# A blockwise delta-rule kernel: the triangular solve moved by one slot part, key projections ahead of score transposes, and the staging of new rows released by all steps at once

## The chip, the cores and the metric

The kernel runs on one core of one Trainium2 chip. Its engines are TensorE (PE in the profile, with its weight loads as PEld), VectorE (DVE), ScalarE (ACT), GpSimd (POOL) and SyncE (SP, which here only starts transfers). The metric is the device time of one launch in microseconds; lower is better.

## The reference

The reference is one transformer block over 32 sequences of 512 tokens and 256 features (8 heads of 32):

```python
q, k, v = silu(x @ Wq), silu(x @ Wk), silu(x @ Wv)
log_f = log_sigmoid(x @ Wf1 @ Wf2)
beta = sigmoid(x @ Wbeta) * 2.0
k = k / sqrt(sum(k * k) + EPS);  k_ = -beta * k
# per token two steps (decay, then write), state S is 32 x 32 per head:
S = exp(g) * S + a_t * (b_t @ S) + k_t * v_t
o = q_t @ S
y = o * sigmoid(x @ Wog1 @ Wog2);  y = rms_normalised_per_head(y) * norm_w
x = layernorm(x + y @ Wo)
x = layernorm(x + x @ W.T + b + x @ (up_aux @ lora_up @ lora_down @ down_aux).T)
```

The recurrence is computed in blocks of 8 tokens. Each token has two steps, so a block has 16 rows. Inside a block the rows depend on one another through a lower triangular 16 x 16 matrix for each head, whose inverse is found by forward substitution (the solve).

## The kernel before

**Groups and slots.** 16 tokens of each of the 32 sequences make a group of 512 tokens, and there are 32 groups. One iteration `j` of every engine's program has 8 slots. In each slot the state of one of 8 chunks of group `j` is advanced, and beside it stands a piece of dense work for other groups: group `j+1` is made ready (scores, solve), group `j+2` is projected and decayed, groups `j-1`, `j-2` and `j-3` are finished (output projection, layer norms, feed-forward, store). Each engine has its own hand-written program; a wait on a semaphore (`wait_ge`) is all that ties them. Engines run their programs strictly in the order written.

**The scan part of a slot.** PE runs `deltas()` (L741), `updates()` (L733) and `right_sides()` (L750). ACT copies the result of the second into `delta` (L869), the queries into `qs` (L890) and masks `wa_now` (L883). DVE does `update()` (outputs, L1110, and the transposed state change, L1118) and `turn_right_sides()` (L1126, and the transpose into `x_now`, L1129). POOL adds and decays the state (L476, L480). SP stages the operands of the next slot (`t_now`, `wa_now`, `uq_now`, `s_now`). PE's `deltas()` of a slot waits for `qs` of the slot before, hence for `x_now`.

**The dense part on PE by slot.** Slot 0: value projection of group `j+1`, half 0 (L591), scores of pair 0 (`pair(0)`, L725), half 1, scores of pair 1. Slot 1: gate, pair 2, the small projection, pair 3. Slot 2: `turn_scores` (16 transposes of the score matrices, L623, stage `nt`), then the key projections (L591, stage `k`). Slot 3: query projections, transposes, `beta` and `f`. Slot 4: feed-forward (L643). Slot 5: sums of squares (L614). Slot 6: output projection (L704). Slot 7: `turn` of the inverses (L715, stage `tt`).

**The solve.** ACT copies the transposed scores into `low` (L991). POOL fills `inv` with the identity (L490). DVE then runs 15 steps `p` of two operations each (L1167 a product, L1171 a sum into `inv`): steps 0 and 1 in slot 2, steps 2 to 8 in slot 3, steps 9 to 14 in slot 4. After them, still in slot 4, DVE bounds `dd` (L1234, "the floor"); ACT's logarithm of `dd` (L1032) waits for it. POOL's bias addition (L500, four operations on `h_row`) waits for step 8 of the solve, so that it stands in a stretch in which DVE is idle.

**Staging the new rows.** At the end of iteration `j` DVE writes the rows `u` (L1308) and `q` (L1311) of group `j+2` into `uqv`, behind `turn_part(7)`. It does so in two halves of the 16 sequence pairs, each over both feature halves: two `u` operations, one `q` operation, and the same again; `u_ready` and `q_ready` count 2 for a group. In iteration `j+1`, slot 0, SP stages the keys `w_a` and `inv` (L362, `stage_w`), then for each half waits for its `u` and `q` and issues `stage_uq` (L357: first into `uq_a`, then into the buffer that the profile calls `low`). Only behind these stand, in SP's order, `t_now`, `wa_now` and the rest of slot 0. `pair(0)` on PE reads `w_a` and `uq_a`, `pair(1)` the other two buffers (`inv` and `low` lend their storage).

**Banks.** `FILLS` is the order in which the dense stages take three PSUM banks in turn; PE's `claim` waits until the stage three places earlier in it has been read out. `nt` pieces 2 and 3 use the banks of the scores instead.

Of the kernel before, what the change touches and what calls it, by code (L numbers as in the profile page):

```python
# [7 lines left out]
ALU = mybir.AluOpType  # L8
# [66 lines left out]
def delta_block(nc, x, xt, wq, wk, wv, wf1, wf2, wbeta, wog1, wog2, norm_w, wo, ffn_wt, ffn_b,  # L75
# [30 lines left out]
    FILLS = [(s, i) for some in ("v", "gate", "small", "nt", "k", "q", "ht", ("beta", "f"), "ff", "yss", "kss", "wo", "tt")  # L106
# [9 lines left out]
    with ExitStack() as ctx:  # L116
# [119 lines left out]
        u_ready = signal("u_ready", 2)  # L236
        w_ready = signal("w_ready", 1)
        q_ready = signal("q_ready", 2)
# [104 lines left out]
        def _(sp):  # L343
# [26 lines left out]
            def iteration(j, c):  # L370
                for n in range(CH):
                    if n == 0 and there(j + 1):
                        sp.wait_ge(w_ready.handle, w_ready.at(j + 1, 1))
                        stage_w(0)
                        if there(j):
                            sp.wait_ge(inv_spread.handle, inv_spread.at(j, GB))
                        stage_w(1)
                        for k in range(2):
                            u_made = held(sp, first, u_ready.at(j + 1, k + 1))
                            q_made = held(sp, second, q_ready.at(j + 1, k + 1))  # L380
                            sp.wait_ge(u_ready.handle, u_made)
                            sp.wait_ge(q_ready.handle, q_made)
                            stage_uq(1 - c, k)
# [66 lines left out]
        def _(pool):  # L450
# [32 lines left out]
            def iteration(j, c):  # L483
                for n in range(3):
                    decay_part(j, c, n)
                if there(j + 1):
                    made = held(pool, until, a_filled.at(j + 1, NPAIR))
                    pool.wait_ge(set_up.handle, N_SET_UP)
                    pool.wait_ge(a_filled.handle, made)
                    pool.tensor_copy(inv[:, :, :, :], cf[:, C_EYE:C_EYE + ROWS * ROWS].rearrange(  # L490
                        "p (i j) -> p i j", i=ROWS).unsqueeze(2).to_broadcast([P, ROWS, HPH, ROWS])
                                     ).then_inc(inv_set.handle, 1)
                decay_part(j, c, 3)
# [40 lines left out]
        def _(pe):  # L534
# [132 lines left out]
            def dense2(j):  # L667
                if there(j + 1):
                    turn_scores(j)
                if there(j + 2):  # L670
                    for f in range(HF):
                        project(j, "k", 0, f)

# [188 lines left out]
        def _(act):  # L862
# [68 lines left out]
            def iteration(j, c):  # L931
# [53 lines left out]
                if next_one:  # L985
                    for k in range(4):
# [6 lines left out]
                if front:  # L993
                    for f in range(HF):
                        act.wait_ge(filled["k"].handle, filled["k"].at(j + 2, f + 1))
                        act.activation(k_col[:, f, :], bank("k", f)[:, :], ACT.Silu).then_inc(drained["k"].handle, 1)
# [83 lines left out]
        def _(dve):  # L1080
# [93 lines left out]
            def iteration(j, c):  # L1174
# [39 lines left out]
                if next_one:  # L1214
# [4 lines left out]
                    dve.wait_ge(inv_set.handle, inv_set.at(j + 1, 1))  # L1219
                    dve.wait_ge(drained["nt"].handle, drained["nt"].at(j + 1, 4 * GB))  # L1220
                    solve(j + 1, 0, 2)
# [3 lines left out]
                if next_one:  # L1225
                    solve(j + 1, 2, 9)
# [3 lines left out]
                if next_one:  # L1230
                    solve(j + 1, 9, ROWS - 1)
                if front:
                    dve.wait_ge(drained["f"].handle, drained["f"].at(j + 2, HF))
                    dve.tensor_scalar(dd[:, :, :, 1:SLOTS], dd[:, :, :, 1:SLOTS], MAX_FALL, None,  # L1234
                                      ALU.min).then_inc(e_floored.handle, 1)

# [58 lines left out]
                if front:  # L1295
                    dve.wait_ge(ep_ready.handle, ep_ready.at(j + 2, 1))
                    dve.wait_ge(kb_ready.handle, kb_ready.at(j + 2, 1))
                    if there(j):
                        dve.wait_ge(first_in.handle, first_in.at(j, 32 * CH))
                    dve.wait_ge(drained["q"].handle, drained["q"].at(j + 2, HF))  # L1300
                    rows = uqv[c][:, :, 0:HF * UQ].rearrange("p q (x r) -> p x q r", r=RQ)
                    keys = kb_col[:, :, :].rearrange("p f (b q t) -> p (f b) q t", b=GB, t=TB)
                    asked = q_col[:, :, :].rearrange("p f (b q t) -> p (f b) q t", b=GB, t=TB)
# [62 lines left out]
```

## Time and profile before

| | |
|---|---|
| time, median of 3 runs | 2457.52 us (2456.09 to 2467.03) |
| the profiled execution's own time | 2467.03 us |
| its span | 2465.2 us |
| granted TensorE clock, mean | 0.967 |
| PE busy | 2101.8 us, 85% |
| DVE busy | 1755.7 us, 71% |
| ACT busy | 1595.4 us, 65% |
| POOL busy | 871.1 us, 35% |

The profile is of one execution. Busy shares are averages over slots that have different limits. A row of the timeline names the start of a run of like instructions, how long the run took, and in brackets how long the engine had been idle before it and what it had waited for; "issue" is a wait for nothing that the profile shows. Many engine operations of this kernel overlap by some 0.05 to 0.1 us where they follow one another.

### The profile page before, as it was taken

How to read it: one execution, taken by the hardware profiler on the slowest of the kernel's cores; microseconds unless marked ns; L12 is line 12 of the kernel's file. 1: busy time of each engine (PE TensorE's matmuls, PEld its weight loads, DVE VectorE, ACT ScalarE, POOL GpSimd, SP SyncE). 2: the span in 40 equal slices, each digit the busy share in tenths (PEclk: the TensorE clock that was granted, in tenths of full speed). 3: DMA queues.
4: the chain of work that ended last, by engine and by line, in shares of the span. 5: the costliest groups of instructions: out<-in, count | busy, mean ns of one | idle time of the engine just before them, and what ended most of it. 6: DMA issues, size and time to landing. Idle time of an engine off the chain costs nothing.

```text
span 2465.2 us, 191716 instructions
## 1 busy us (share of the span) xinstructions
PE 2101.8 (85%) x85960; PEld 1583.9 (64%) x85960; DVE 1755.7 (71%) x4196; ACT 1595.4 (65%) x3016; POOL 871.1 (35%) x837
## 2 busy tenths in 40 slices
PE   5778888888888888898888898888889888898784
PEld 2456566666666666666666666666666666666573
DVE  2577477887777788777778777777877777787633
ACT  3556476666767766676666666766667676666544
POOL 1133233333333433334333433333343333333330
PEclk8989899999999999999999999999999999999987
DMA  3243344433444443344444334444434444433431
GB/s 102 83 120 105 93 139 143 135 116 118 134 134 141 143 135 106 120 135 141 143 131 136 105 123 141 135 143 133 128 108 131 136 139 143 134 114 119 120 112 39
DMA packets 558366, 305.46 MB, mean 124 GB/s; under 512 B 417186, under 2 KB 517152, under 8 KB 558240
## 3 DMA queue, kind: packets, MB, share of 16 engines
q1 hardware_dynamic: 558240, 304.19, 41.5%
q14 instruction: 97, 0.79, 0.1%
q8 instruction: 29, 0.48, 0.1%
HBM read 35.66 MB, written 16.78 MB: 21 GB/s over the span
## 4 chain that ended last, share of the span: by engine, by line
PE 50%; DVE 29%; issue 15%; ACT 5%; DMA 0%; DVEq 0%; SPq 0%; ACTq 0%
PE bank L591 12%; PE bank L725 7%; PE bank L750 7%; PE wide L733 7%; PE wide L741 4%; DVE dd L1252 4%; DVE inv L1171 3%; DVE uq_a L1167 3%; DVE change L1118 3%; PE bank L664 3%; PE bank L623 2%; DVE k_col L1271 2%; DVE w_col L1282 2%; ACT t_t L899 2%; PE bank L608 2%
## 5 line engine op out<-in xcount | busy, mean ns | idle before, releaser
L476 POOL TENSOR_TENSOR state<-state,change 128x512 f32<-128x512 f32 x252 | 347.9, 1380 | 1262.9 <-DVE change L1118 1262.9
L591 PE MATMUL bank<-x_col,w_kqv 128*128 128x512 f32 x768 | 365.9, 613 | 40.1 <-issue 27.7
L750 PE MATMUL bank<-uq_now,s_now 32*32 32x24 f32 x32768 | 364.9, 187 | 8.1 <-issue 8.1
L750 PEld LDWEIGHTS bank<-uq_now,s_now 32*32 32x32 f32 x32768 | 350.7, 105 | 13.2 <-issue 8.7
L733 PE MATMUL wide<-wa_now,delta 32*32 32x80 f32 x16512 | 348.4, 233 | 3.5 <-ACT wa_now L883 2.5
L869 ACT ACTIVATE delta<-wide 128x256 f32<-128x256 f32 x256 | 97.8, 382 | 357.4 <-DVE change L1118 352.0
L733 PEld LDWEIGHTS wide<-wa_now,delta 32*32 32x32 f32 x16512 | 306.9, 107 | 5.6 <-DMA wa_now<-aq 2.7
L1142 DVE COPY_PREDICATED aq<-ci,bank 128x128 f32<-128x128 int32 x256 | 77.1, 301 | 316.3 <-PE bank L725 161.2
L480 POOL TENSOR_TENSOR state<-state,edge 128x512 f32<-128x512 f32 x252 | 292.6, 1161 | 19.8
L741 PEld LDWEIGHTS wide<-x_now,t_now 32*32 32x32 f32 x16448 | 176.0, 108 | 170.4 <-issue 169.8
L741 PE MATMUL wide<-x_now,t_now 32*32 32x32 f32 x16448 | 202.9, 196 | 63.2 <-issue 41.5
L591 PEld LDWEIGHTS bank<-x_col,w_kqv 128*128 128x128 f32 x768 | 137.7, 192 | 178.3 <-issue 159.2
L1167 DVE TENSOR_TENSOR uq_a<-low,inv 128x60 f32<-128x60 f32 (+7 forms) x480 | 190.9, 398 | 76.7 <-ACT low L991 63.4
L883 ACT ACTIVATE wa_now<-w_row,cf 128x256 f32<-128x256 f32 x512 | 229.7, 498 | 0.8
L1171 DVE TENSOR_TENSOR inv<-inv,uq_a 128x60 f32<-128x60 f32 (+7 forms) x480 | 215.1, 448 | 16.5
L1110 DVE TENSOR_TENSOR o_col<-qs,wide 128x64 f32<-128x64 f32 x512 | 88.7, 214 | 164.1 <-PE wide L733 161.2
L1118 DVE STREAM_TRANSPOSE change<-wide 128x256 f32<-128x256 f32 x512 | 197.4, 423 | 0.0
L890 ACT ACTIVATE qs<-bank 128x128 f32<-128x128 f32 x256 | 71.1, 278 | 176.2 <-DVE x_now L1129 171.9
L927 ACT ACTIVATE a_low<-bank 128x256 f32<-128x256 f32 x256 | 136.9, 626 | 46.9 <-PE bank L725 45.3
L500 POOL TENSOR_TENSOR h_row<-h_row,bias_row 128x256 f32<-128x256 f32 x128 | 89.1, 729 | 214.9 <-DVE inv L1171 162.3
L704 PE MATMUL bank<-w_out,y_col 128*128 128x256 f32 x512 | 119.9, 388 | 27.9 <-DVE y_col L1264 27.2
L643 PE MATMUL bank<-w_ffn,a_low 128*128 128x256 f32 x512 | 122.7, 394 | 21.2 <-issue 19.8
(96 smaller groups left out, 3780.0 us busy)
## 6 DMA issues: line engine op xcount, KB each, us to landing
s_now<-state SPq DMA_DIRECT2D x256, 256.0 KB, 2.5
uq_now<-uqv SPq DMA_DIRECT2D x256, 192.0 KB, 2.4
t_now<-t_t SPq DMA_DIRECT2D x256, 128.0 KB
uq_a<-uqv SPq DMA_DIRECT2D x64, 384.0 KB, 3.1
low<-uqv SPq DMA_DIRECT2D x64, 384.0 KB
x_col<-in_xt_dram SPq DMA_DIRECT2D x32, 512.0 KB, 4.4
w_a<-w_col SPq DMA_DIRECT2D x64, 256.0 KB, 3.6
inv<-w_col SPq DMA_DIRECT2D x64, 256.0 KB
```

The lines of the kernel that those rows point to most:

```text
L476: pool.tensor_tensor(mine, mine, change[m % 2][:, :, :, :].rearrange("p m b v -> p (m b) v"), ALU.add).then_inc(s_added.handle, 1)
L480: pool.tensor_tensor(mine, mine, decay.unsqueeze(2).to_broadcast([P, CT * GB, HD]), ALU.mult).then_inc(state_ready.handle, 1)
L591: mm = pe.matmul(ps[:, :], w_kqv[:, a, w, f * P:(f + 1) * P], x_col[:, a, :], start=a == 0, stop=a == KT - 1)
L725: mm = pe.matmul(a_banks[m // CT][quarter(h), m % CT, :, :].rearrange("p b r -> p (b r)"), w_a[c][quarter(h), m, :], uq_of(uq_a[c], m % HF ...
L733: mm = pe.matmul(up_bank[quarter(h), m % HF, m // HF, :].rearrange("p (k e) -> p k e", e=PIECE), delta[quarter(h), m, :], wa_now[quarter(h ...
L741: mm = pe.matmul(p2_bank[quarter(h), m % HF, m // HF, :], t_now[quarter(h), m, :], x_now[quarter(h), m, :], start=True, stop=True)
L750: mm = pe.matmul(p1_bank[quarter(h), m, b, :], s_now[quarter(h), m, b, :], uq_of(uq_now, m % HF)[quarter(h), m // HF, b * RQ:(b + 1) * RQ] ...
L883: act.activation(dst, rows, ACT.Copy, scale=cf[:, C_TAKE + b:C_TAKE + b + 1]).then_inc(w_masked.handle, 1)
L927: act.activation(a_low[:, :, :, n * CT:(n + 1) * CT].rearrange("p i b m -> p m b i"), a_banks[i][:, :, :, 0:ROWS], ACT.Copy).then_inc(low_ ...
L1118: last = dve.transpose(dst[:, f, :, :], up_bank[:, f, :, 0:GB * HD])
L1167: dve.tensor_tensor(step, low[:, p + 1:ROWS, :, p:p + 1].to_broadcast(size), inv[:, p:p + 1, :, 0:width].to_broadcast(size), ALU.mult).the ...
L1171: dve.tensor_tensor(inv[:, p + 1:ROWS, :, 0:width], inv[:, p + 1:ROWS, :, 0:width], step, ALU.add).then_inc(solve_step.handle, 1)
```

## The change

Five edits on the programs of the engines:

1. DVE: no solve step in slot 2. Steps 0 to 7 stand in slot 3, steps 8 to 10 in slot 4, then the floor of `dd`, then steps 11 to 14, still in slot 4. POOL's bias addition waits for step 7 in place of step 8.
2. The identity is written into `inv` by ACT in slot 2, no longer by POOL.
3. In slot 2 PE projects the keys ahead of the score transposes, ACT reads them out in the same order, and `FILLS` has `k` ahead of `nt`.
4. DVE writes all four `u` operations (one for each feature half and step, over all 16 pairs) and then both `q` operations; `u_ready` and `q_ready` count 1 for a group.
5. SP waits once for all of `u` and `q` and then issues both `stage_uq`.

```diff
-    FILLS = [... "small", "nt", "k", "q", ...]
+    FILLS = [... "small", "k", "nt", "q", ...]
...
-                        for k in range(2):
-                            u_made = held(sp, first, u_ready.at(j + 1, k + 1))
-                            q_made = held(sp, second, q_ready.at(j + 1, k + 1))
-                            sp.wait_ge(u_ready.handle, u_made)
-                            sp.wait_ge(q_ready.handle, q_made)
-                            stage_uq(1 - c, k)
+                        u_made, q_made = held(sp, first, u_ready.at(j + 1, 1)), held(sp, second, q_ready.at(j + 1, 1))
+                        sp.wait_ge(u_ready.handle, u_made)
+                        sp.wait_ge(q_ready.handle, q_made)
+                        stage_uq(1 - c, 0)
+                        stage_uq(1 - c, 1)
...
# POOL
-                    pool.tensor_copy(inv[:, :, :, :], cf[...] ).then_inc(inv_set.handle, 1)
-                        pool.wait_ge(solve_step.handle, solve_step.at(j + 1, 2 * 9))
+                        pool.wait_ge(solve_step.handle, solve_step.at(j + 1, 2 * 8))
...
# PE, slot 2
+                if there(j + 2):
+                    for f in range(HF):
+                        project(j, "k", 0, f)
                 if there(j + 1):
                     turn_scores(j)
-                if there(j + 2):
-                    for f in range(HF):
-                        project(j, "k", 0, f)
...
# ACT, slot 2
+                    act.activation(inv[:, :, :, :], cf[...], ACT.Copy).then_inc(inv_set.handle, 1)
+                # the two key read-outs (Silu) now stand here, ahead of the copies into low
...
# DVE
-                    solve(j + 1, 0, 2)        # slot 2
-                    solve(j + 1, 2, 9)        # slot 3
+                    solve(j + 1, 0, 8)        # slot 3
-                    solve(j + 1, 9, ROWS - 1) # slot 4, ahead of the floor
+                    solve(j + 1, 8, 11)       # slot 4, ahead of the floor
+                    solve(j + 1, 11, ROWS - 1) # slot 4, behind the floor
...
-                    for i in range(2):
-                        own = slice(i * TILES // HF // 2, (i + 1) * TILES // HF // 2)
-                        for s in range(STEPS):
-                            last = dve.tensor_tensor(rows[:, :, own, s:ROWS:STEPS], keys[:, :, own, :],
-                                                     falls[:, :, own, s:s + TB], ALU.mult)
-                        last.then_inc(u_ready.handle, 1)
-                        dve.tensor_tensor(rows[:, :, own, ROWS:RQ], ...).then_inc(q_ready.handle, 1)
+                    for f in range(HF):
+                        for s in range(STEPS):
+                            last = dve.tensor_tensor(by_token(uq_of(uqv[c], f), RQ, slice(s, ROWS, STEPS)),
+                                                     tokens_of(kb_col[:, f, :]), slots_of(ep, f, s), ALU.mult)
+                    last.then_inc(u_ready.handle, 1)
+                    for f in range(HF):
+                        last = dve.tensor_tensor(by_token(uq_of(uqv[c], f), RQ, slice(ROWS, RQ)), ...)
+                    last.then_inc(q_ready.handle, 1)
```

On DVE, at the border of slots 3 and 4 (`128x36x7` is step 6, `128x32x8` step 7, `128x28x9` step 8 of the solve; `o_col`, `change` and `x_now` are the scan part of slot 4), there stands before:

```order
L1170 REGISTER_ALU
L1171 TENSOR_TENSOR inv<-inv,uq_a 128x32x8
L1166 REGISTER_ALU
L1167 TENSOR_TENSOR uq_a<-low,inv 128x252
L1170 REGISTER_ALU
L1171 TENSOR_TENSOR inv<-inv,uq_a 128x28x9
L1102 REGISTER_ALU
L1110 TENSOR_TENSOR o_col<-qs,wide 128x4x2x8 x2
L1118 STREAM_TRANSPOSE change<-wide 128x4x64 x2
```

and now:

```order
L1165 REGISTER_ALU
L1166 TENSOR_TENSOR inv<-inv,uq_a 128x32x8
L1097 REGISTER_ALU
L1105 TENSOR_TENSOR o_col<-qs,wide 128x4x2x8 x2
L1113 STREAM_TRANSPOSE change<-wide 128x4x64 x2
L1121 TENSOR_TENSOR bank<-bank,uqv 128x16x8
L1124 STREAM_TRANSPOSE x_now<-bank 128x256
L1161 REGISTER_ALU
L1162 TENSOR_TENSOR uq_a<-low,inv 128x252
L1165 REGISTER_ALU
L1166 TENSOR_TENSOR inv<-inv,uq_a 128x28x9
```

Step 8 (two operations) has moved from slot 3, ahead of the scan part of slot 4, to behind it.

On DVE at the end of slot 4 (`128x12x13` is the sum of step 12, `dd` the floor, `o_col` the start of slot 5) there stands before:

```order
L1171 TENSOR_TENSOR inv<-inv,uq_a 128x12x13
L1166 REGISTER_ALU
L1167 TENSOR_TENSOR uq_a<-low,inv 128x112
L1170 REGISTER_ALU
L1171 TENSOR_TENSOR inv<-inv,uq_a 128x8x14
L1166 REGISTER_ALU
L1167 TENSOR_TENSOR uq_a<-low,inv 128x60
L1170 REGISTER_ALU
L1171 TENSOR_TENSOR inv<-inv,uq_a 128x4x15
L1233 ISA
L1234 TENSOR_SCALAR dd<-dd 128x128x8
L1102 REGISTER_ALU
```

and now, further up in the same slot:

```order
L1162 TENSOR_TENSOR uq_a<-low,inv 128x220
L1165 REGISTER_ALU
L1166 TENSOR_TENSOR inv<-inv,uq_a 128x20x11
L1227 ISA
L1228 TENSOR_SCALAR dd<-dd 128x128x8
L1161 REGISTER_ALU
L1162 TENSOR_TENSOR uq_a<-low,inv 128x192
L1165 REGISTER_ALU
L1166 TENSOR_TENSOR inv<-inv,uq_a 128x16x12
```

The floor has moved ahead of the last four steps of the solve.

On DVE at the end of the iteration (behind `x_now` of slot 7, ahead of `o_col` of the next slot 0) there stands before:

```order
L1126 TENSOR_TENSOR bank<-bank,uqv 128x16x8
L1129 STREAM_TRANSPOSE x_now<-bank 128x256
L1299 ISA
L1308 TENSOR_TENSOR uqv<-kb_col,ep 128x4x16x8 x2
L1311 TENSOR_TENSOR uqv<-q_col,ep 128x4x16x8
L1308 TENSOR_TENSOR uqv<-kb_col,ep 128x4x16x8 x2
L1311 TENSOR_TENSOR uqv<-q_col,ep 128x4x16x8
L1102 REGISTER_ALU
```

and now:

```order
L1121 TENSOR_TENSOR bank<-bank,uqv 128x16x8
L1124 STREAM_TRANSPOSE x_now<-bank 128x256
L1295 ISA
L1298 TENSOR_TENSOR uqv<-kb_col,ep 128x2x32x8 x4
L1303 TENSOR_TENSOR uqv<-q_col,ep 128x2x32x8 x2
L1097 REGISTER_ALU
```

There are six operations of 512 elements for each partition before and after; the point at which a first half is complete is gone.

## Rows read from the trace of the kernel before

**Rows 1.** The page, part 1: busy time, share of the span, instructions.

```profile
PE 2101.8 (85%) x85960; PEld 1583.9 (64%) x85960; DVE 1755.7 (71%) x4196; ACT 1595.4 (65%) x3016; POOL 871.1 (35%) x837
```

**Rows 2.** PE's timeline: start, us, line, tiles, count, [idle before <-releaser].

```profile
1264.74 1.53 PE L715 MATMUL bank<-cf,both 128*128 128x128 f32 x12 [0.75 <-DVE x_row L1291]
1266.44 0.74 PE L741 MATMUL wide<-x_now,t_now 32*32 32x32 f32 x64 [0.17 <-ACT qs L890]
...
1270.04 1.98 PE L591 MATMUL bank<-x_col,w_kqv 128*128 128x512 f32 x4 [0.41 <-ACT t_t L899]
1271.95 1.60 PE L725 MATMUL bank<-uq_a,w_a 32*32 32x48 f32 x128
...
1298.05 0.75 PE L741 MATMUL wide<-x_now,t_now 32*32 32x32 f32 x64
...
1338.43 0.74 PE L741 MATMUL wide<-x_now,t_now 32*32 32x32 f32 x64 [0.17 <-ACT qs L890]
...
1344.19 1.65 PE L725 MATMUL bank<-uq_a,w_a 32*32 32x48 f32 x128 [0.18 <-issue]
```

**Rows 3.** The chain of waits, 1262 to 1342 us: start, us, what.

```profile
1312.57 0.84 DVE uq_a L1167
...
1340.54 1.36 DVE uqv L1308 x2
```

**Rows 4.** DVE's timeline, the solve around slot 4.

```profile
1308.10 0.42 DVE L1167 TENSOR_TENSOR uq_a<-low,inv 128x252 f32<-128x252 f32 x1
...
1310.63 0.35 DVE L1110 TENSOR_TENSOR o_col<-qs,wide 128x64 f32<-128x64 f32 x2 [1.66 <-PE wide L733]
...
1312.57 0.83 DVE L1167 TENSOR_TENSOR uq_a<-low,inv 128x240 f32<-128x240 f32 x1
1313.44 1.14 DVE L1171 TENSOR_TENSOR inv<-inv,uq_a 128x240 f32<-128x240 f32 x1
```

**Rows 5.** SP's queue of transfers, the two stagings, and a first one later.

```profile
1268.63 0.59 SPq L357 DMA_DIRECT2D uq_a<-uqv  x1
1270.69 0.59 SPq L357 DMA_DIRECT2D low<-uqv  x1
...
1340.62 0.59 SPq L357 DMA_DIRECT2D uq_a<-uqv  x1
```

**Rows 6.** POOL's timeline in the same stretch.

```profile
1309.14 2.78 POOL L500 TENSOR_TENSOR h_row<-h_row,bias_row 128x256 f32<-128x256 f32 x4 [5.60 <-DVE inv L1171]
...
1313.22 1.09 POOL L480 TENSOR_TENSOR state<-state,edge 128x512 f32<-128x512 f32 x1
```

**Rows 7.** ACT's timeline in slots 2 and 3.

```profile
1293.87 3.19 ACT L991 ACTIVATE low<-bank 64x256 f32<-64x256 f32 x8
...
1301.10 0.38 ACT L869 ACTIVATE delta<-wide 128x256 f32<-128x256 f32 x1 [2.34 <-DVE change L1118]
...
1303.04 1.04 ACT L1002 ACTIVATE r_col<-y_col 128x1024 f32<-128x1024 f32 x1
```

**Rows 8.** DVE's timeline, the last row operation of a group.

```profile
1269.83 0.78 DVE L1311 TENSOR_TENSOR uqv<-q_col,ep 128x512 f32<-128x512 f32 x1
```

**Rows 9.** The tile `uq_a`: from issue to landing of its 64 transfers.

```profile
DMA to landing us min/median/max: 2.9/3.1/4.6
```

**Rows 10.** DVE's groups by line: busy us, mean ns of one, idle before.

```profile
L1308 DVE TENSOR_TENSOR uqv<-kb_col,ep 128x512 f32<-128x512 f32 x128 | 107.4, 878 | 0.0
L1282 DVE TENSOR_TENSOR w_col<-k_col,em 128x512 f32<-128x512 f32 x128 | 80.0, 683 | 0.5 <-ACT em L1062 0.5
```

**Rows 11.** Two stretches: us, busy PE, PEld, DVE, ACT, POOL, granted clock, DMA, GB/s.

```profile
1406.00:1409.70 3.70, 2.03 (x56) 1.69 (x45) 3.67 (x11) 0.38 (x1) 1.34 (x2) 1.00 0.55 159
1409.70:1413.10 3.40, 3.40 (x115) 3.07 (x116) 3.40 (x5) 2.99 (x6) 3.32 (x5) 0.50 0.60 135
```

**Rows 12.** PE's timeline, `deltas()` at the start of two groups.

```profile
1410.83 1.08 PE L741 MATMUL wide<-x_now,t_now 32*32 32x32 f32 x64
...
1484.14 0.94 PE L741 MATMUL wide<-x_now,t_now 32*32 32x32 f32 x64
```

More of the change, by code:

```diff
@@ L105, in delta_block @@
     PER_BANK = {s: GB if s == "nt" else 1 for s in STAGES}
-    FILLS = [(s, i) for some in ("v", "gate", "small", "nt", "k", "q", "ht", ("beta", "f"), "ff", "yss", "kss", "wo", "tt")
+    FILLS = [(s, i) for some in ("v", "gate", "small", "k", "nt", "q", "ht", ("beta", "f"), "ff", "yss", "kss", "wo", "tt")
              for i in range(2) for s in ((some,) if isinstance(some, str) else some)
@@ L235, in delta_block @@
         kb_ready = signal("kb_ready", 1)
-        u_ready = signal("u_ready", 2)
+        u_ready = signal("u_ready", 1)
         w_ready = signal("w_ready", 1)
-        q_ready = signal("q_ready", 2)
+        q_ready = signal("q_ready", 1)
         edge_ready = signal("edge_ready", 2 * HF)
@@ L483, in iteration @@
             def iteration(j, c):
-                for n in range(3):
+                for n in range(4):
                     decay_part(j, c, n)
[L486 to L493, printed above, removed]
                 if there(j - 2):
                     if there(j + 1):
-                        pool.wait_ge(solve_step.handle, solve_step.at(j + 1, 2 * 9))
+                        pool.wait_ge(solve_step.handle, solve_step.at(j + 1, 2 * 8))
                     for t in range(TT):
@@ L667, in dense2 @@
             def dense2(j):
-                if there(j + 1):
-                    turn_scores(j)
                 if there(j + 2):
@@ L672, in dense2 @@
                         project(j, "k", 0, f)
+                if there(j + 1):
+                    turn_scores(j)
             def dense3(j):
@@ L985, in iteration @@
                 if next_one:
+                    act.activation(inv[:, :, :, :], cf[:, C_EYE:C_EYE + ROWS * ROWS].rearrange(
+                        "p (i j) -> p i j", i=ROWS).unsqueeze(2).to_broadcast([P, ROWS, HPH, ROWS]),
+                                   ACT.Copy).then_inc(inv_set.handle, 1)
+                if front:
+                    for f in range(HF):
+                        act.wait_ge(filled["k"].handle, filled["k"].at(j + 2, f + 1))
+                        act.activation(k_col[:, f, :], bank("k", f)[:, :], ACT.Silu).then_inc(drained["k"].handle, 1)
+                if next_one:
                     for k in range(4):
@@ L1225, in iteration @@
                 if next_one:
-                    solve(j + 1, 2, 9)
+                    dve.wait_ge(inv_set.handle, inv_set.at(j + 1, 1))
+                    dve.wait_ge(drained["nt"].handle, drained["nt"].at(j + 1, 4 * GB))
+                    solve(j + 1, 0, 8)
                 scan_part(4)
@@ L1299, in iteration @@
                         dve.wait_ge(first_in.handle, first_in.at(j, 32 * CH))
[L1300 to L1312 removed]
+                    for f in range(HF):
[3 more added lines that the diff above has]
+                    last.then_inc(u_ready.handle, 1)
+                    dve.wait_ge(drained["q"].handle, drained["q"].at(j + 2, HF))
+                    for f in range(HF):
+                        last = dve.tensor_tensor(by_token(uq_of(uqv[c], f), RQ, slice(ROWS, RQ)),
+                                                 tokens_of(q_col[:, f, :]), slots_of(ep, f, 1), ALU.mult)
+                    last.then_inc(q_ready.handle, 1)
             for j in range(-2, FIRST):
```

9 lines of the change are left out of this document (1 added, 8 removed).

## The prediction

> **What bounds the kernel now.** I read the busy shares first. PE is at 85%, DVE at 71%, and neither says which one is waited for [rows 1]. Then PE's timeline of one group. From the start of one group's `deltas()` to the next one's it is 1266.44 to 1338.43, 71.99 us, and nearly all gaps of PE are short ones put down to "issue". Three are waits for others: 0.75 us for DVE's `x_row`, 0.17 for ACT's `qs`, which follows DVE's `x_now`, and 0.41 for ACT's `t_t` [rows 2]. They stand in slot 7 and early slot 0. Third, the chain of waits: between 1312.57 (slot 4, the solve) and 1340.54 (the rows `u` of the next group) it lies mostly on DVE [rows 3]. DVE is idle just ahead of that, 1.66 us at the start of slot 4 [rows 4]. So a group has two regimes. In slots 0 to 3 PE sets the pace and DVE has gaps. From slot 4's scan part to the start of the next slot 0 DVE runs without a pause and PE meets it with nothing to spare. Work added to DVE before 1310.63 is free up to 1.66 us; work added after it delays `x_row` and `x_now` of slot 7 one for one, and so PE's next slot 0. A second tight place is `pair(0)`: the transfer into `uq_a` is issued at 1268.63 and the scores start at 1271.95, as the value projection ends (1270.04 + 1.98 = 1272.02); in the next group they start 0.18 late, 3.57 us after the issue at 1340.62 [rows 2, 5].
>
> **The solve (edit 1).** Step 8 starts at 1308.10 and slot 3's solve ends at 1310.63 - 1.66 = 1308.97, so the step costs 0.87 us, with the space behind it 0.91 [rows 4]. It moves from the side where DVE is idle to the side where it is not: +0.91 us on the end of the group. Steps 0 and 1 come into slot 3 for it. They are four operations of 60 and 112 elements for each partition against step 8's 252, which take at most 0.42 each; I take 0.3 and a small space, 1.3 us. Slot 3 on DVE gets 0.4 us longer and its idle 1.66 covers that. But POOL's bias addition starts when the solve's last step of slot 3 is done (1309.14, 2.78 us long), and now ends 0.4 later, and the state update behind it too. DVE's first two operations of slot 4 took 0.83 and 1.14 us, where the 252-element product took 0.42; the second ended at 1314.58, just behind POOL's L480, which ended at 1314.31 [rows 4, 6]. DVE therefore waits for POOL's operation here. If POOL comes 0.4 later, DVE's second operation ends 0.4 later. Bounds 0 and 0.9 (if the four small operations cost as much as two of step 8's pairs); I take 0.4. The term is 0.91 + 0.4 = 1.3 us for a group, with 0.9 and 1.8 as ends.
>
> The Trainium skill (SBUF, "Who interferes with whom") says that a VectorE instruction with two SBUF inputs and a GpSimd instruction that reads SBUF take the same port pair, and that the later one is blocked for the whole of the other. By that rule the 0.4 is passed on in full; without it the term would be 0.9 us and the whole sum 12 us less. The trace agrees, with 1.14 us against 0.42.
>
> Moving the floor ahead of steps 11 to 14 costs DVE nothing. It gives ACT its logarithm some 1 us earlier, and ACT has no wait there that DVE's busy stretch needs shortened, since DVE is busy throughout.
>
> **Identity, keys first, banks (edits 2 and 3).** ACT gets one copy of 1024 elements for each partition; its operation of that size took 1.04 us [rows 7]. PE's dense work in slot 2 is the same in sum, so the transposes end where the keys did, about 1298.05 [rows 2]. The copies into `low` take 3.19 us for eight and now run behind the read-outs of the keys, to about 1300.2, in place of ending at 1297.06. DVE does not want them before its slot 3 solve at about 1302, and ACT's next need is at 1301.10, behind 2.34 us of idle time [rows 7]. The cover is thus 1 us of ACT's idle time and 1.8 us ahead of the solve. Cost nothing; were the cover gone, the solve would start late by what is missing and eat first into DVE's 1.66. The second `nt` bank now waits for the first key read-out, which ACT does after the identity, at about 1295.5, while PE gets there at 1296.9. POOL loses an operation in a stretch where DVE is idle: nothing.
>
> **Staging (edits 4 and 5).** The last `q` operation ends at 1269.83 + 0.78 = 1270.61, and SP issued the second staging at 1270.69 [rows 5, 8]. Now the first is issued there as well: 2.06 us later, 4.25 us after the group's `deltas()` at 1266.44. Landing takes 3.1 us in the median [rows 9], or 3.57 by the group whose scores visibly waited [rows 2, 5]. `pair(0)` then starts 7.35 to 7.82 us into the group in place of 5.51: PE stands 1.8 to 2.3 us, and I take 2.0. Nothing hides this. Behind it PE has the second value half and `pair(1)`, whose own operands are issued 0.7 us behind and land in time. What is queued behind the waiting SP is `t_now`, `wa_now`, `uq_now` and `s_now` of the next slot, 0.7 us later each, needed 11.7 us into the group: covered. No later gap of slots 0 to 3 is a wait that the lost time could be taken from. The new operations walk 2 x 32 x 8 elements in place of 4 x 16 x 8. If they ran like L1282 (683 ns) instead of L1308 (878 ns, which contains the blocked first one) [rows 10], six of them would save 0.6 us at most by the undisturbed ones; lower end of this term 1.3, upper end 2.4.
>
> The Trainium skill (DMA: Bandwidth & Descriptors, "Anatomy of one DMA") gives a transfer a fixed cost near 2.0 us plus its bytes at 436 GB/s. For 128 x 8 x 96 floats that is 2.9 us as an estimate from that page; by it PE would stand 1.6 us and the sum would be 12 us lower. The trace's shortest landing is 2.9 and its median 3.1 us.
>
> **The clock.** In 1406.0 to 1409.7 PE was busy 2.03 of 3.70 us, at full clock; in the 3.4 us behind it the granted clock was 0.50, that is 1.2 in place of 2.4 GHz [rows 11]. The group that holds slow stretches of this kind, 1410.83 to 1484.14, took 73.31 us, 1.3 more than 71.99 [rows 2, 12]. A stop of 2 us on PE beside the 0.41 that precedes it is as large an idle share. I expect such a slow stretch behind it in two groups of three: 0.67 x 1.3 = 0.9 us a group. The new stop of about 1.3 us ahead of the output projection in slot 6 (it waits for DVE) can cause them too, but there PE has 1 to 2 us to spare against DVE. Bounds 0 and 1.8.
>
> **The sum.** 1.3 + 2.0 + 0.9 = 4.2 us a group, in 31 groups that have a successor: 130 us, and 2 us for the first staging in the lead-in. The profiled execution took 2467.0 us (span 2465.2 and 1.8 around it), 9.5 above the median of the runs shown. 2467 + 132 = 2599, less 9.5 is 2589.
>
> **The rivals.**
> (a) Half of it: the new forms of `u` and `q` are faster (stop of 1.3 us), POOL's shift is not passed on (0.9) and the clock holds. 2.2 x 31 = 68, so 2526 us. For it speaks that all three are choices between ends; against it the row of 3.57 us and the group of 73.31 us.
> (b) The clock falls behind both stops in nearly every group: 1.5 + 2.2 + 2.2 = 5.9 us a group, 183 us, 2640. For it: PE's idle share becomes larger than where it fell before. Against it: in slot 6 DVE hides a slower PE.
> (c) Faster. The earlier floor frees ACT, DVE's stretch of slots 4 to 7 becomes shorter than PE's, and the 0.75 and 0.17 us of slot 7 and part of the 0.41 go: 1.2 x 31 = 37 us less, 2420. This decides only if DVE's stretch shrinks at all; but DVE has no wait for ACT in it and gets 0.9 us more to do.
> (d) The staging is not what `pair(0)` needs last and POOL's idle time swallows step 8: no change, 2457. Against it the start of the scores as soon as the transfer has landed, and DVE without a pause.
>
> **How the numbers follow.** Forecast 2589 with 0.62, (a) 0.17, (b) 0.12, (c) 0.05, (d) 0.04. The range is 2520 to 2640; within 0.5% (12 us) is about what a measurement can tell from no change. Faster 0.05, same 0.04, slower 0.91.
>
> **What would show it.** In the new profile the first of the two stagings should stand 4.3 us behind `deltas()` of slot 0 and `pair(0)` 7.3 to 7.8 behind it, with an idle PE ahead of it. `deltas()` of slot 0 should come 1.3 us later behind slot 4's `right_sides()` than now. The granted clock should fall below 0.967 in the mean, with half-clock stretches in most groups. DVE should show no wait for `low`. The prediction is wrong if the scores start under 6 us into the group, if DVE's stretch does not lengthen, or if DVE waits for `low` at the start of slot 3's solve.

## The result, and the profile after

The changed kernel takes 2534.06 us (median of 4 runs, 2530.41 to 2536.88) where the kernel before takes 2462.28 (4 runs). The ratio is 1.0292, 95% interval 1.0259 to 1.0326: 72 us slower. Forecast were 2589 us, in a range of 2520 to 2640.

To see where it went I laid the start of every slot side by side, in both traces. A slot starts with `deltas()` on PE. Up to the start of the fourth group nothing differs (326.7 us before, 326.0 after). Then come 27 steady groups, up to 2279.6 and 2348.8 us. They take 72.33 us each before and 74.92 after; 27 x 2.59 = 70 us is the whole difference of the two spans (2465.2 and 2535.0). By slot, medians over the 27 groups:

| slot | 0 | 1 | 2 | 3 | 4 | 5 | 6 | 7 |
|---|---|---|---|---|---|---|---|---|
| before, us | 11.72 | 10.79 | 9.22 | 10.65 | 7.46 | 7.53 | 7.57 | 7.18 |
| after, us | 12.96 | 10.74 | 9.12 | 10.62 | 7.48 | 8.74 | 7.57 | 7.16 |

By the medians two slots got longer, slot 0 by 1.24 and slot 5 by 1.21 us, and no other. By the means slot 0 got 1.47 us longer (11.70 to 13.17), slot 5 1.75 (7.53 to 9.28), and slot 7 got 0.52 shorter (7.42 to 6.90); what lies between means and medians is mostly PE at half clock, as told below. The page of the changed kernel (the span; then busy time and share of each engine; then the chain that ended last by engine):

```profile
span 2535.0 us, 191611 instructions
...
PE 2121.5 (84%) x85960; PEld 1591.0 (63%) x85960; DVE 1764.5 (70%) x4196; ACT 1627.2 (64%) x3048; POOL 838.3 (33%) x805
...
PE 57%; DVE 22%; issue 15%; ACT 5%; DMA 1%; SPq 0%; DVEq 0%; ACTq 0%
```

Busy times have hardly moved against [rows 1]. ACT has 32 us more and POOL 33 us less, which is the identity: 32 operations of about 1.05 us that changed engines. The busy shares would not have shown where 70 us went.

**Slot 0.** PE's timeline of a group of the changed kernel (start, us, line, tiles, count, idle before and its releaser), which answers to [rows 2]:

```profile
1375.79 0.75 PE L732 MATMUL wide<-x_now,t_now 32*32 32x32 f32 x64
...
1379.24 1.98 PE L582 MATMUL bank<-x_col,w_kqv 128*128 128x512 f32 x4 [0.44 <-ACT t_t L890]
1383.01 1.62 PE L716 MATMUL bank<-uq_a,w_a 32*32 32x48 f32 x128 [1.79 <-issue]
1384.66 1.98 PE L582 MATMUL bank<-x_col,w_kqv 128*128 128x512 f32 x4
1386.57 1.56 PE L716 MATMUL bank<-low,inv 32*32 32x48 f32 x128
1388.72 0.74 PE L732 MATMUL wide<-x_now,t_now 32*32 32x32 f32 x64 [0.59 <-issue]
```

The scores of pair 0 (L716) start 7.22 us into the group in place of 5.51, behind a stop of 1.79 us. The page names "issue" as its releaser, but SP's queue shows what it is:

```profile
1379.62 0.59 SPq L357 DMA_DIRECT2D uq_a<-uqv  x1
1380.26 0.68 SPq L357 DMA_DIRECT2D low<-uqv  x1
```

The two stagings now stand 0.64 us apart, where they were 2.06 apart [rows 5], and the scores start 3.39 us behind the first. The scores of pair 1 start 10.78 us into the group, in place of 9.56, with no gap ahead of them: before there was often a small gap for `a_low`, which part of the stop replaced. In the median over the 27 groups the scores of pair 0 start 1.59 us later (5.63 before, 7.22 after) and those of pair 1 1.20 later (9.58, 10.78). So a stop of 1.79 us costs the slot 1.24.

**Slot 5.** PE's timeline again, in the group before:

```profile
1355.75 1.12 PE L605 MATMUL bank<-r_col,cf 128*128 128x512 f32 x2 [0.68 <-issue]
1357.79 2.01 PE L605 MATMUL bank<-r_col,cf 128*128 128x512 f32 x2 [0.91 <-DVE h_row L1239]
```

This is the sum of squares of `y`. Its second half takes the bank that the feed-forward filled in slot 4, and must wait until DVE has added that into `h_row`. It does so in all 27 groups, for 0.95 us in the median, and in none of them before. The second line also shows the clock: the same two operations take 2.01 us where the first pair took 1.12. The stretches before and from 1357.90 (us, busy PE, PEld, DVE, ACT, POOL, granted clock, DMA, GB/s):

```profile
1352.00:1357.90 5.90, 4.31 (x259) 3.35 (x258) 5.62 (x18) 2.25 (x5) 1.27 (x1) 1.00 0.34 111
1357.90:1361.30 3.40, 3.40 (x4) 1.32 (x5) 3.40 (x5) 2.37 (x4) 1.05 (x1) 0.50 0.00 0
```

Nine of the 27 groups have such a half-clock stretch (1.2 in place of 2.4 GHz) in slot 5. DVE and POOL around it:

```profile
1344.60 0.42 DVE L1166 TENSOR_TENSOR inv<-inv,uq_a 128x256 f32<-128x256 f32 x1
1346.40 0.35 DVE L1105 TENSOR_TENSOR o_col<-qs,wide 128x64 f32<-128x64 f32 x2 [1.38 <-PE wide L724]
...
1348.35 1.11 DVE L1162 TENSOR_TENSOR uq_a<-low,inv 128x252 f32<-128x252 f32 x1
1349.50 1.15 DVE L1166 TENSOR_TENSOR inv<-inv,uq_a 128x252 f32<-128x252 f32 x1
...
1355.44 0.35 DVE L1105 TENSOR_TENSOR o_col<-qs,wide 128x64 f32<-128x64 f32 x2
...
1357.08 1.25 DVE L1239 TENSOR_TENSOR h_row<-h_row,bank 128x512 f32<-128x512 f32 x2
...
1345.19 2.77 POOL L491 TENSOR_TENSOR h_row<-h_row,bias_row 128x256 f32<-128x256 f32 x4 [5.96 <-DVE inv L1166]
1347.92 1.27 POOL L475 TENSOR_TENSOR state<-state,change 128x512 f32<-128x512 f32 x1
1349.27 1.11 POOL L479 TENSOR_TENSOR state<-state,edge 128x512 f32<-128x512 f32 x1
```

From slot 4's `deltas()` (1344.41) to DVE's start on slot 5 it is 11.03 us, against 9.92 before: 1.11 us later (in the median over 27 groups 11.09 against 9.88, 1.21 later). POOL's bias addition starts 0.78 us after slot 4's `deltas()` in place of 0.48 [rows 6] (medians 0.84 and 0.45), and DVE's second solve operation of slot 4 ends 0.27 us behind POOL's L479, as it did before [rows 4, 6]. In the list of waits the new one has come in and an old one has shrunk:

```profile
PE bank L605 <- DVE h_row L1239: 30.9, 29, 4.4
...
PE bank L706 <- DVE x_row L1287: 15.2, 20, 1.1
```

Before, PE waited 3.5 us in all for `h_row` and 22.0 us for `x_row`.

**What was hidden as forecast.** ACT's identity and its copies into `low`:

```profile
1329.62 1.07 ACT L977 ACTIVATE inv<-cf 128x1024 f32<-128x1024 f32 x1
...
1332.60 3.18 ACT L990 ACTIVATE low<-bank 64x256 f32<-64x256 f32 x8
...
1336.80 0.38 ACT L860 ACTIVATE delta<-wide 128x256 f32<-128x256 f32 x1 [1.02 <-DVE change L1113]
...
1337.66 0.56 DVE L1162 TENSOR_TENSOR uq_a<-low,inv 128x60 f32<-128x60 f32 x1
```

`low` is complete at 1335.78 and DVE starts the solve at 1337.66. ACT's idle time ahead of `delta` shrinks from 2.34 to 1.02 us [rows 7].

### The profile page after: what moved, and what is told of

Read it like the earlier page. It is cut to its first block, busy times and chain, and to the rows that moved or that the text cites. A ratio compares the mean times of both kernels' runs of the same rounds, so it can differ in the third digit from the quotient of the medians.

```text
span 2535.0 us, 191611 instructions
## 1 busy us (share of the span) xinstructions
PE 2121.5 (84%) x85960; PEld 1591.0 (63%) x85960; DVE 1764.5 (70%) x4196; ACT 1627.2 (64%) x3048; POOL 838.3 (33%) x805
## 4 chain that ended last, share of the span: by engine, by line
PE 57%; DVE 22%; issue 15%; ACT 5%; DMA 1%; SPq 0%; DVEq 0%; ACTq 0%
PE bank L582 15%; PE bank L716 8%; PE bank L741 7%; PE wide L724 7%; PE wide L732 4%; DVE uq_a L1162 4%; DVE inv L1166 4%; ACT t_t L890 3%; DVE dd L1248 3%; PE bank L655 3%; PE bank L614 2%; DVE change L1113 2%; PE bank L605 2%; PE bank L599 2%; DVE k_col L1267 2%
## 5 line engine op out<-in xcount | busy, mean ns | idle before, releaser
L582 PE MATMUL bank<-x_col,w_kqv 128*128 128x512 f32 x768 | 372.4, 622 | 55.9 <-issue 43.7
L479 POOL TENSOR_TENSOR state<-state,edge 128x512 f32<-128x512 f32 x252 | 292.7, 1161 | 19.8
L1162 DVE TENSOR_TENSOR uq_a<-low,inv 128x60 f32<-128x60 f32 (+7 forms) x480 | 200.5, 418 | 17.4 <-ACT low L990 4.1
L716 PEld LDWEIGHTS bank<-uq_a,w_a 32*32 32x32 f32 x8192 | 99.8, 109 | 111.1 <-issue 111.1
L716 PE MATMUL bank<-uq_a,w_a 32*32 32x48 f32 x8192 | 108.7, 208 | 59.0 <-issue 58.9
```

The lines of the kernel that those rows point to most:

```text
L479: pool.tensor_tensor(mine, mine, decay.unsqueeze(2).to_broadcast([P, CT * GB, HD]), ALU.mult).then_inc(state_ready.handle, 1)
L582: mm = pe.matmul(ps[:, :], w_kqv[:, a, w, f * P:(f + 1) * P], x_col[:, a, :], start=a == 0, stop=a == KT - 1)
L716: mm = pe.matmul(a_banks[m // CT][quarter(h), m % CT, :, :].rearrange("p b r -> p (b r)"), w_a[c][quarter(h), m, :], uq_of(uq_a[c], m % HF ...
L1162: dve.tensor_tensor(step, low[:, p + 1:ROWS, :, p:p + 1].to_broadcast(size), inv[:, p:p + 1, :, 0:width].to_broadcast(size), ALU.mult).the ...
```

## Experiments

Each kernel is an edit of the kernel before unless it says otherwise. Each was timed in turn with the kernel before (2460 to 2462 us) on the same chip; the experiments fall into three such sets, so kernels of different sets are best compared by their ratios. "A group" is the mean over the same 27 steady groups in the profiled run; the kernel before has 72.33 us.

### The staging alone

The diff is that of edits 4 and 5 shown ahead of the prediction, without the others.

> The kernel before with the staging edits alone (all u, then all q; one wait, then both stagings). My theory: PE stands about 1.5 us in slot 0 of each of the 27 steady groups, since the scores of pair 0 start 7.2 to 7.6 us into the group instead of 5.5 to 5.9; 27 x 1.5 = 40 us slower, about 1.6%, near 2500 us. Rival: the solve's move costs everything and the staging is hidden, then no change. Rival: staging costs what the prediction said, 2.0 us and a half-clock stretch in two groups of three, about 78 us.

Measured: 2512.89 us, ratio 1.0197 (1.0167 to 1.0227). A group takes 73.89 us, 1.56 more, all of it in slot 0 (mean 13.25 in place of 11.70). The first rival falls, and so does the size in the second.

### SyncE's wait alone

```diff
-                        for k in range(2):
-                            u_made = held(sp, first, u_ready.at(j + 1, k + 1))
-                            q_made = held(sp, second, q_ready.at(j + 1, k + 1))
-                            sp.wait_ge(u_ready.handle, u_made)
-                            sp.wait_ge(q_ready.handle, q_made)
-                            stage_uq(1 - c, k)
+                        u_made, q_made = held(sp, first, u_ready.at(j + 1, 2)), held(sp, second, q_ready.at(j + 1, 2))
+                        sp.wait_ge(u_ready.handle, u_made)
+                        sp.wait_ge(q_ready.handle, q_made)
+                        stage_uq(1 - c, 0)
+                        stage_uq(1 - c, 1)
```

> The kernel before with SyncE alone changed: it waits for both halves of u and q and then issues both stagings; VectorE's operations stay in their halves and forms. My theory: the loss is the later issue and the new form of the operations is worth nothing, so the same 40 us slower as with both staging edits. Rival: the form of the operations matters (2 x 32 x 8 against 4 x 16 x 8), then this differs from the other by up to 0.5 us a group, 13 us.

Measured: 2506.6 us, ratio 1.0189 (1.0156 to 1.0221); a group takes 73.71 us. The intervals of the two overlap. The loss is the later issue. In the traces the new forms are only a little faster (the `u` operation takes 870 ns in the mean in place of 878, the `q` operation 762 in place of 778), which the times cannot tell.

### The solve alone

```diff
-                    solve(j + 1, 0, 2)        # slot 2
-                    solve(j + 1, 2, 9)        # slot 3
+                    solve(j + 1, 0, 8)        # slot 3
-                    solve(j + 1, 9, ROWS - 1) # slot 4, ahead of the floor
+                    solve(j + 1, 8, 11)
+                    solve(j + 1, 11, ROWS - 1) # slot 4, behind the floor
-                        pool.wait_ge(solve_step.handle, solve_step.at(j + 1, 2 * 9))
+                        pool.wait_ge(solve_step.handle, solve_step.at(j + 1, 2 * 8))
```

> The kernel before with the solve's edit alone (steps 0 to 7 in slot 3, 8 to 10, the floor, 11 to 14 in slot 4, and GpSimd's wait for step 7). My theory: VectorE starts slot 5 about 1.1 us later and TensorE waits that long for it once a group: 27 x 1.1 = 30 us slower, 1.2%, near 2490 us. Rival: VectorE's busy stretch has room and the loss is all in the staging, then no change.

Measured: 2493.6 us, ratio 1.0123 (1.0094 to 1.0151). A group takes 73.46 us, 1.13 more, with slot 5 at a median of 8.76 and half-clock stretches there in 12 of the 27 groups. The two parts add up: 1.56 + 1.13 = 2.69 us a group, and the whole change costs 2.59.

### Identity and keys alone

The diff is that of edits 2 and 3.

> The kernel before with the identity on ScalarE and the keys ahead of the transposes alone; the solve keeps steps 0 and 1 in slot 2. The copies into low now end some 3 us later, so steps 0 and 1 in slot 2 come late: VectorE waits until about the end of slot 2 with them and update(3) is delayed by up to 1 us. My theory: that falls in slots 2 and 3, where VectorE has gaps and TensorE sets the pace, so no change within 0.5%. Rival: the delay reaches slot 4 and costs 0.5 to 1 us a group, 13 to 27 us.

Measured: 2492.26 us, ratio 1.0123 (1.0094 to 1.0153). A group takes 73.30 us, and the 0.97 more is again in slot 5 (median 8.47): the rival holds. The edits that "cost nothing" cost as much as the solve's when steps 0 and 1 stay in slot 2. DVE then waits for `low` until late in slot 2 and starts its solve in slot 3 0.88 us later within the slot (medians 4.80 and 3.92 us behind `deltas()`). How such a delay can get past DVE's idle time at the start of slot 4 is what the next kernel asks.

### The solve begun late, and nothing else

```diff
-                    solve(j + 1, 0, 2)        # slot 2
-                    solve(j + 1, 2, 9)        # slot 3
+                    solve(j + 1, 0, 9)        # slot 3
```

> The kernel before with steps 0 and 1 of the solve in slot 3 instead of slot 2 (steps 0 to 8 in slot 3, 9 to 14 and the floor in slot 4 as before, GpSimd still waits for step 8). VectorE's solve in slot 3 gets about 1.3 us longer and just fits into its idle 1.66 us. Theory of the GpSimd link: its bias addition and with it the state update come 1.2 us later, VectorE's first operations of slot 4 are blocked that much longer, and TensorE waits about 1.2 us in slot 5: 27 x 1.2 = 32 us, near 2492 us. Rival, the cover by idle time that the prediction spoke of: under 0.4 us a group, within 0.5% of the kernel before.

Measured: 2488.8 us, ratio 1.011 (1.0091 to 1.013); a group takes 73.47 us, 1.14 more, and slot 5 has a median of 8.56. Every added operation stands where DVE had idle time, and it costs 1.1%. DVE and POOL at the border of slots 3 and 4 (slot 4's `deltas()` is at 1321.72):

```profile
1323.70 0.35 DVE L1110 TENSOR_TENSOR o_col<-qs,wide 128x64 f32<-128x64 f32 x2 [0.45 <-PE wide L733]
...
1325.65 0.81 DVE L1167 TENSOR_TENSOR uq_a<-low,inv 128x240 f32<-128x240 f32 x1
1326.50 1.36 DVE L1171 TENSOR_TENSOR inv<-inv,uq_a 128x240 f32<-128x240 f32 x1
1327.90 1.11 DVE L1167 TENSOR_TENSOR uq_a<-low,inv 128x220 f32<-128x220 f32 x1
1329.05 0.39 DVE L1171 TENSOR_TENSOR inv<-inv,uq_a 128x220 f32<-128x220 f32 x1
...
1323.42 2.79 POOL L500 TENSOR_TENSOR h_row<-h_row,bias_row 128x256 f32<-128x256 f32 x4 [6.87 <-DVE inv L1171]
1326.15 1.45 POOL L476 TENSOR_TENSOR state<-state,change 128x512 f32<-128x512 f32 x1
1327.68 1.09 POOL L480 TENSOR_TENSOR state<-state,edge 128x512 f32<-128x512 f32 x1
```

DVE is idle for 0.45 us and in time for slot 4. But POOL starts its four additions 1.70 us after `deltas()` (0.48 before), so three of DVE's operations are drawn out, 0.81, 1.36 and 1.11 us where the one behind them takes 0.39. The second ends at 1327.86, just behind POOL's L476 at 1327.60, the third at 1329.01, just behind L480 at 1328.77. DVE's idle time ahead of slot 4 is no cover, since POOL's work hangs on the end of the solve.

The medians over 27 groups bear this out. Between its scan parts of slots 4 and 5 DVE has the same twelve solve operations as before; they take 6.09 us in place of 5.08, and DVE reaches slot 5 10.91 us behind slot 4's `deltas()` in place of 9.88. The kernel with identity and keys alone has the same pattern, which explains its cost: POOL starts 1.65 us behind `deltas()`, the twelve take 5.99 us, and DVE reaches slot 5 after 10.81. No run moved POOL's wait by itself, so the link rests on these times.

The Trainium skill (SBUF, "Who interferes with whom") has the two engines block each other for whole instructions when VectorE reads two SBUF inputs and GpSimd reads SBUF. The trace agrees: each drawn-out operation ends 0.24 to 0.26 us behind a POOL operation.

### The operation for which TensorE waited, put first

On top of the solve alone:

```diff
+                if out_of:
+                    dve.wait_ge(bias_added.handle, ...)   # the addition into h_row, as it stood
+                    ...
                 scan_part(5)
                 turn_part(5)
-                if out_of:
-                    dve.wait_ge(bias_added.handle, ...)
-                    ...
```

> The kernel with the solve's edit alone, and VectorE's addition into h_row, for which TensorE waited in slot 5, moved ahead of the scan part of slot 5. Theory of the busy stretch: the 0.9 us stop in slot 5 goes, but the same lateness of VectorE shows up ahead of the output projection of slot 6 or the transposes of slot 7, and the time stays within 0.5% of the kernel with the solve's edit alone (2494 us). Rival, the bank: the stop was only a badly placed bank, TensorE has no other need of VectorE in slots 6 and 7 in time, and the 1.1 us a group come back, 2464 us.

Measured: 2524.27 us, ratio 1.0252 (1.0231 to 1.0274), 31 us slower than the solve alone. Neither theory said that. The wait for `h_row` did go, but PE's timeline of slot 5 has another, in all 27 groups. PE and DVE:

```profile
1352.64 1.98 PE L614 MATMUL bank<-r_col,cf 128*128 128x512 f32 x4 [0.71 <-issue]
...
1356.98 1.12 PE L614 MATMUL bank<-ss_col,cf 128*128 128x512 f32 x2 [1.50 <-ACT r_col L1040]
...
1352.34 1.28 DVE L1242 TENSOR_TENSOR h_row<-h_row,bank 128x512 f32<-128x512 f32 x2
1353.54 0.34 DVE L1110 TENSOR_TENSOR o_col<-qs,wide 128x64 f32<-128x64 f32 x2
```

DVE's scan part is 1.20 us later, ACT's `delta`, `qs` and `wa_now` wait for it, and ACT's read-out of the sums stands behind these in its program. So the late DVE cannot be helped by this order: what comes first in the slot makes the other wait. Since the edit itself puts 1.20 us ahead of the scan part, it does not decide between the two theories. `y_col` and `x_row` of slots 6 and 7 are waited for too (slot 7 takes a median of 7.62 us).

### The stop made longer

On top of the staging alone:

```diff
-                        stage_uq(1 - c, 0)
-                        stage_uq(1 - c, 1)
+                        stage_uq(1 - c, 1)
+                        stage_uq(1 - c, 0)
```

> The kernel with the staging edits alone, but SyncE issues the second staging first, so that the one that TensorE waits for comes 0.64 us later still and shares the transfer engines. Theory: the stop in slot 0 grows by 0.7 to 1.5 us; 27 x 1.0 = 27 us over the staging edits alone (about 2537 us), and half-clock stretches in slot 0 become more frequent than 5 groups of 27. Rival: the first staging's landing is not what the scores wait for, no change against 2510 us.

Measured: 2579.49 us, ratio 1.0473 (1.0445 to 1.05). A group takes 76.69 us, 2.80 more than with the staging alone, nearly all of it in slot 0 (mean 15.86 against 13.25). That is far more than the 0.64 us by which the issue was put off. The stop itself grew by 1.06 us in the mean (1.58 to 2.64), since the scores also start 3.88 us behind the issue in the median, where they started 3.32 behind it. PE's timeline of such a group:

```profile
1334.35 2.78 PE L724 MATMUL bank<-uq_a,w_a 32*32 32x48 f32 x128 [2.02 <-issue]
1337.06 2.35 PE L590 MATMUL bank<-x_col,w_kqv 128*128 128x512 f32 x4
```

The scores take 2.78 us and the value half 2.35, where they took 1.60 and 1.98 [rows 2]: PE is at half clock. Of 27 groups 25 have such a stretch in slot 0 behind the stop, with stops of 1.99 to 3.32 us. With the staging alone 5 of 27 have one (stops of 0.74 to 2.11 in all groups, 1.97 to 2.10 in these five), and in the changed kernel 4 of 27 (0.89 to 2.05, and 1.92 to 2.05 in these four). So of the 2.80 us the longer stop is about 1.1 and the slower clock most of the rest.

### The opposite edit

```diff
-                    solve(j + 1, 0, 2)        # slot 2
+                    solve(j + 1, 0, 4)
-                    solve(j + 1, 2, 9)        # slot 3
+                    solve(j + 1, 4, 11)
-                    solve(j + 1, 9, ROWS - 1) # slot 4
+                    solve(j + 1, 11, ROWS - 1)
-                        pool.wait_ge(solve_step.handle, solve_step.at(j + 1, 2 * 9))
+                        pool.wait_ge(solve_step.handle, solve_step.at(j + 1, 2 * 11))
```

> The kernel before with the opposite edit: steps 0 to 3 in slot 2, 4 to 10 in slot 3, 11 to 14 in slot 4, GpSimd's bias addition behind step 10. VectorE's busy stretch from slot 4 gets 1.5 to 1.7 us shorter. Theory: the 0.75 us wait for x_row in slot 7 and the 0.17 at slot 0 go and slot 7 takes 6.0 us instead of 7.2: 27 x 1.2 = 32 us faster, near 2428 us. Rival: the stretch is only as long as TensorE's own work and nothing is gained; or GpSimd comes late and takes it back.

Measured: 2441.47 us, ratio 0.9927 (0.9904 to 0.995), faster than both kernels. It was run once more:

> The early solve once more beside it on the same chip, so that the two are compared under the same conditions: 2441 us, 0.7% faster than the kernel before.

Measured: 2441.19 us, ratio 0.9929 (0.9902 to 0.9957). The sign was right and the size was not. A group takes 71.86 us, 0.47 less and not 1.2. DVE's and PE's timelines show why:

```profile
1301.83 0.35 DVE L1110 TENSOR_TENSOR o_col<-qs,wide 128x64 f32<-128x64 f32 x2 [1.01 <-PE wide L733]
...
1319.99 1.53 PE L715 MATMUL bank<-cf,both 128*128 128x128 f32 x12 [0.29 <-DVE x_row L1291]
```

DVE now waits for PE at the start of slot 5. Its busy stretch begins anew there. Between the scan parts of slots 4 and 5 its solve operations take 3.66 us in place of 5.08 in the median: of these 1.4 us saved, 1.0 is idle time. The wait for `x_row` shrinks from 0.75 to 0.29 us. In 27 groups slot 7 never takes over 8 us, where it did in five before: of the ten half-clock stretches that the 27 groups had, all at the end of slot 7, one is left.

### The idle time used

On top of the early solve, the addition into `h_row` ahead of the scan part of slot 5, as in the experiment above.

> The kernel with the solve moved earlier (steps 0 to 3, 4 to 10, 11 to 14 in slots 2, 3, 4), and VectorE's addition into h_row ahead of the scan part of slot 5, where VectorE was idle for 1.01 us. Theory: the idle time is used, VectorE's busy stretch of slots 5 to 7 gets 1.0 us shorter, the waits of 0.29 and 0.17 us in and behind slot 7 go, the rows u and q are written earlier within the group, and the stop ahead of the first scores gets shorter: 0.5 to 1 us a group, 14 to 27 us under the early solve's 2441, near 2422 us. Rival: ScalarE's read-outs of slot 5 are delayed by 0.1 to 0.3 us as they were by over a microsecond in the late version, and TensorE's wait for them takes the gain back, no change against 2441.

Measured: 2438.93 us, ratio 0.991 (0.9888 to 0.9931), not to be told from the early solve. A group takes 71.64 us. The wait for `x_row` is gone, slot 7 takes 6.53 us in the median, but the 0.17 us for `qs` stays, and the stop ahead of the first scores is as long as without (0.38 us in the mean, 0.05 before). The staging follows `x_now` of slot 7 by a fixed amount of DVE's work, and PE's next group starts by the same `x_now`, so neither moves against the other. The theory had that wrong.

## Why the prediction held, point by point

- **The solve, 1.3 us a group.** Alone it is 1.13. Step 8 and POOL's lateness behind it both show in the trace. In the median over 27 groups DVE is 1.21 us later at slot 5, 0.82 of it by step 8; POOL is 0.39 later against `deltas()`, where 0.4 was taken, and DVE's first solve operation of slot 4 takes 1.19 us in place of 0.80, so it was passed on in full.
- **Where it comes up.** Named were slot 6, ahead of the output projection, and slot 7. It was slot 5, in the second half of the sum of squares, by the bank that `h_row` is read from. This step of the reasoning failed in place, not in size. The list of waits of before had it in one row of 3.5 us, and the ring of banks told that the stage three places back is the feed-forward; I had only asked which data PE needed, not which bank.
- **Free up to 1.66 us.** The prediction said that work added to DVE ahead of slot 4 is free up to its idle time. That is wrong, and the solve begun late shows it: 1.1% for work that fits into that time. The same text had counted POOL's delay as a term of 0.4, so the sum lost nothing by it, but the step fails as it stands.
- **Identity and keys, nothing.** True in the change, where `low` is ready 1.9 us ahead of its use. It depends on edit 1: alone, the two edits cost 1.2%. That they only cost nothing together with the solve's move was seen for slot 3 and not worked out for slot 2.
- **The staging, 2.0 us.** The scores start 7.22 us into the group in the median over 27 groups, just under the 7.35 to 7.82 forecast (13 groups lie at 7.38 to 7.64, the others at 6.48 to 7.22). The stop ahead of them is 1.8 us. Slot 0 got only 1.24 us longer in the median, where 2.0 was the term: it was taken a little too large, and it left out that pair 1 had had gaps of its own, which took back 0.4 us. Alone the staging costs 1.56 us in the mean. The Trainium skill (DMA: Bandwidth & Descriptors, "Anatomy of one DMA") gives a fixed cost and a rate for transfers that GpSimd issues, and from them the prediction took an estimate of 2.9 us; these transfers are issued by SP. The median landing in this trace is 3.1 us, and the scores start 3.39 us behind the issue in the group shown.
- **The clock, 0.9 us.** This is the term that was mis-sized. Two stops in three in slot 0 were to be followed by a half-clock stretch; 4 of 27 were. The price of one was right there: the group that has only this stretch took 75.97 us, 1.4 more than the 74.55 of the 12 groups that neither hold one nor follow one. The place was in part wrong. Nine groups have a stretch in slot 5, behind the stop that the solve's edit made, and five at the end of slot 7: 18 in all in 15 groups, where before there were ten, all in slot 7; the mean granted clock went from 0.967 to 0.960. A stretch in slot 5 makes that slot 1.7 us longer (10.4 in place of 8.7), but then PE comes late enough for `x_row` that slot 7 takes 5.97 us in place of 7.16, and the four groups that hold only this one take 74.83 us, 0.3 more than those without. This is the reason that the prediction gave against its rival (b), that DVE hides a slower PE. What a group takes in the mean above the sum of its slots' medians is 0.53 us after and 0.21 before, so by this estimate the clock costs about 0.3 us a group. The swapped staging shows that more was near: with stops of 1.99 us and up 25 of 27 are followed by a stretch in slot 0.
- **The number of groups.** 31 were counted, 27 carry the whole difference. The three groups ahead of the steady ones come out even (326.7 and 326.0 us); they have waits of several microseconds of their own, and that these hide the cost is argued, not shown.
- **The sum.** 1.13 + 1.56 us, less 0.1, in 27 groups is 70 us, where 4.2 us in 31 groups made 130. Of the 60 us too much, about 16 are the clock (0.6 x 27), 17 the four groups, and 21 the stop in slot 0 (2.0 - 1.24, times 27); the solve's stop has only about 2 us of it (1.3 - 1.21, times 27), and some 4 us are left open.
- **The rivals.** Half of it (2526 us) was nearer to the measured 2534 than the forecast, and that is in part luck. Of its three reasons one came true in part, a clock that mostly holds in slot 0. POOL's shift was passed on in full. The stop was shorter than 2.0 us, but not by faster operations (870 ns in place of 878). Rival (b) had the clock fall behind both stops in nearly every group: 4 and 9 of 27 did. The others fall: DVE's stretch got longer, and the staging is what pair 0 needs last.

## What to carry to other kernels

Idle time on an engine covers added work only if nothing on another engine hangs on when that work ends; look for who waits for its last operation, and whether that one shares something with the engine itself. When work on the tight engine gets later, the first place at which it is felt may be a buffer to be freed and not a result to be read, so walk the ring of buffers as well as the data. And where transfers are issued behind half of the work, merging the waits for both halves costs the time of the second half if what needs the first is next.

## What the runs showed of the hardware

The granted clock does not follow from the length of one stop. In the changed kernel stops of 0.89 to 2.05 us in slot 0 left PE at 2.4 GHz in 23 of 27 groups. In slot 5 a gap of 0.68 us and one of 0.91 stand close together, and there the clock went to 1.2 GHz in 9 of 27 groups. In the swapped staging stops of 1.99 to 3.32 us in slot 0 were followed by 1.2 GHz in 25 of 27. In the changed kernel two neighbouring stretches show one such fall in slot 0 (us, busy PE, PEld, DVE, ACT, POOL, granted clock, DMA, GB/s):

```profile
1302.00:1306.00 4.00, 2.25 (x36) 0.84 (x23) 3.96 (x12) 2.90 (x6) 2.21 (x4) 1.00 0.39 105
1306.00:1309.40 3.40, 2.69 (x128) 2.60 (x128) 0.71 (x6) 0.51 (x2) 0.67 (x1) 0.60 0.98 296
```

So 1.06 us more of stop cost 2.80 us a group in the swapped staging. An experiment that adds a small wait can measure mostly the clock. What a half-clock stretch costs depends on the engine that sets the pace behind it: about 1.4 us in slot 0 of the changed kernel, and 0.3 in slot 5, where PE had to wait for DVE two slots later anyway.
